# The scan's B and C rows: one-hot matmuls and copies replaced by a DRAM round trip with broadcast loads

**Trace summary.** One profiled execution on the slowest core, in us unless ns is written; L12 is line 12 of the kernel. 1 busy time (PEld: TensorE's weight loads), 2 busy tenths in 40 slices (PEclk: granted clock), 3 DMA queues, 4 the chain that ended last, 5 costly groups with the idle time before them and its releaser, 6 DMA issues. The chain is left out here.

```text
span 3035.5 us, 30755 instructions
## 1 busy us (share of the span) xinstructions
PE 2570.2 (85%) x9760; PEld 1410.9 (46%) x9760; DVE 1864.3 (61%) x3513; ACT 1342.4 (44%) x2832; POOL 934.0 (31%) x717
## 2 busy tenths in 40 slices
PE   3997989898988989888888988889898898889554
PEld 2554544454445544455444544455444554445212
DVE  3333468735795358844687357963597546874484
ACT  2343355443554345543554435543454335544331
POOL 0113334232342314333242323423142332424241
PEclk9898989898898989989898988989898898989755
DMA  6002000200002010020002000020100200010000
GB/s 267 28 15 82 22 21 15 75 15 32 21 15 75 12 36 22 9 81 26 21 15 66 24 32 21 15 75 12 36 22 8 82 26 21 15 54 32 4 0 4
DMA packets 34837, 110.25 MB, mean 36 GB/s; under 512 B 3168, under 2 KB 12384, under 8 KB 33760
## 3 DMA queue, kind: packets, MB, share of 16 engines
q1 hardware_dynamic: 34656, 108.08, 10.6%
HBM read 97.45 MB, written 10.62 MB: 36 GB/s over the span
## 5 line engine op out<-in xcount | busy, mean ns | idle before, releaser
L1314 POOL TENSOR_TENSOR work_b<-work_b 128x512 f32<-128x512 f32 x256 | 338.7, 1324 | 655.1 <-ACT work_b L807 364.8
L1346 POOL TENSOR_TENSOR work<-work 128x512 f32<-128x512 f32 x264 | 337.9, 1280 | 515.1 <-ACT work L919 486.9
L848 ACT ACTIVATE work<-bank,work 128x128 f32<-128x128 f32 (+3 forms) x512 | 266.5, 524 | 509.4 <-DVE work L1130 507.2
L571 PE MATMUL bank<-work 64*128 64x128 f32 (+3 forms) x1024 | 441.6, 513 | 27.4 <-ACT work L848 25.5
L1230 DVE TENSOR_TENSOR work<-work,bank 128x512 f32<-128x512 f32 x256 | 175.9, 687 | 452.9 <-PE bank L702 452.9
L1130 DVE TENSOR_REDUCE work<-bank 128x1 f32<-128x128 f32 (+3 forms) x512 | 234.0, 484 | 271.6 <-PE bank L572 268.9
L1029 DVE TENSOR_TENSOR_SCAN work_b<-work_b 128x512 f32<-128x512 f32 x256 | 331.2, 1294 | 40.9 <-ACT work_b L815 39.4
L403 PE MATMUL bank<-xT_h_a,workr 128*128 128x512 f32 x784 | 323.9, 413 | 0.0
L1322 POOL TENSOR_TENSOR work<-work 128x512 f32<-128x512 f32 x128 | 195.5, 1528 | 386.8 <-DVE work L1124 386.2
L915 ACT ACTIVATE work<-bank 128x512 f32<-128x512 f32 x264 | 157.5, 597 | 336.6 <-PE bank L403 336.4
L674 PE MATMUL bank<-work 128*128 128x512 f32 x528 | 296.3, 646 | 0.0
(11 more groups left out here) (206 smaller groups left out, 4287.2 us busy)
## 6 DMA issues: line engine op xcount, KB each, us to landing
workr<-wqk_split SPq DMA_DIRECT2D x64, 512.0 KB, 3.3
workr<-wg_low SPq DMA_DIRECT2D x24, 704.0 KB, 4.2
work<-in_wd SPq DMA_DIRECT2D x24, 704.0 KB, 4.2
workr<-wu_low SPq DMA_DIRECT2D x32, 512.0 KB, 3.6
wqk_split<-workr SPq DMA_DIRECT2D x16, 256.0 KB, 11.0
work<-in_wg SPq DMA_DIRECT2D x1, 2112.0 KB, 16.5
work<-in_wu SPq DMA_DIRECT2D x1, 2112.0 KB, 21.5
wg_low<-workr SPq DMA_DIRECT2D x2, 1056.0 KB, 4.1
```

What stands on the lines that cost most here:

```text
L571: mm(o, q_rot[r, p % 2, rows], k_rot[r, p % 2, 0:N], start=True, stop=False)
L848: ac(prob[:, n % 2, PROB_OFF[qb]:PROB_OFF[qb] + N], o[:, c0:c0 + N], ACT.Exp, bias=nmax[:, un % 8:un % 8 + 1], accum_out=rsum[:, un % 8:un ...
L1314: Q.tensor_tensor(dBu[:, m % 2, :], du[:, i, :], Bs[:, s % 2, :], ALU.mult).then_inc(sem["dBu_done"], 1)
L1346: Q.tensor_tensor(hid[:, j % NHID, :], sg[:, j % 2, :], su, ALU.mult).then_inc(sem["act1_done"], 1)
```

**Old kernel.**

- median of 3 runs: 3031.28 us (3030.76 to 3065.8)
- profiled execution: 3037.25 us, its span 3035.5 us, mean granted TensorE clock 0.902
- TensorE matmuls (PE) busy: 2570.2 us, 85%
- VectorE (DVE) busy: 1864.3 us, 61%
- ScalarE (ACT) busy: 1342.4 us, 44%
- GpSimd (POOL) busy: 934.0 us, 31%
- spread matmuls, L448: 264 in all, 177.6 us, mean 673 ns
- their copies on ScalarE, L807: 256 in all, 153.1 us, mean 598 ns
- load of 512 KB of weights from DRAM on the same queue (`wqk_split`): 64 in all, 3.3 us from issue to landing

**Computes.**

```python
ssm_in = x_conv @ W_xproj.T                      # 1 + 2*16 numbers for each token
dt_raw, B_ssm, C_ssm = ssm_in[..., :1], ssm_in[..., 1:17], ssm_in[..., 17:]
delta = softplus(dt_raw @ W_dt.T + b_dt)         # 256 channels
deltaA = exp(delta[..., None] * A)               # 16 states a channel
deltaB_u = delta[..., None] * B_ssm[:, :, None, :] * x_conv[..., None]
h = dA * h + dBu                                 # along the tokens
y = einsum('bds,bs->bd', h, c)                   # c: the token's row of C
```

**Patch.** The 32 rows of B and C are copied from PSUM to SBUF by VectorE once in a turn (32 x 512, into the space of the first `dBu` buffer, not yet in use), stored to DRAM by one transfer, and read back by 32 transfers, each of which writes one row to all 128 partitions (256 KB). Two buffers of B and two of C alternate as before. The transfers stand on SyncE's queue, two slots ahead of the first use of a row, among the loads of the attention weights, which before were all issued at the start of the turn as their buffers came free and now stand at every second head. The matmuls that spread the rows and ScalarE's copies are gone; the matmul for dt stays.

```diff
+        rows_out = dBu[0:2 * DS, 0, :]
+        bc_rows = nc.dram_tensor("bc_rows", (2 * DS, S), F32, kind="Internal").ap()
@@ sync
+                    def load_row(s, c):
+                        if s == 0 and not c:
+                            sp.wait_ge(sem["rows_kept"], 1)
+                            sp.dma_start(bc_rows, rows_out).then_inc(sem["rows_stored"], 16)
+                            sp.wait_ge(sem["rows_stored"], 16)
+                            sp.wait_ge(sem["conv_done"], NI)
+                        if s >= 2:
+                            sp.wait_ge(sem["hc_done" if c else "dBu_done"], NI * (s - 1))
+                        row = (DS if c else 0) + s
+                        sp.dma_start((Cs if c else Bs)[:, s % 2, :], bc_rows[row:row + 1, :].broadcast_to([P, S]))\
+                            .then_inc(sem[("C_in" if c else "B_in") + str(s % 2)], 16)
+
+                    def slot(k):
+                        if not B:
+                            return
+                        if k == 2:
+                            for s, c in ((0, 0), (0, 1), (1, 0), (1, 1)):
+                                load_row(s, c)
+                        s, odd = divmod(k - DECAY + 2, 2)
+                        if not odd and 2 <= s < DS:
+                            load_row(s, 0)
+                        s, odd = divmod(k - READ + 2, 2)
+                        if not odd and 2 <= s < DS:
+                            load_row(s, 1)
+                        load_wqk(0)
+                        load_wqk(1)
+                    for n in range(H):
+                        if A and n % 2 == 0 and 2 + n // 2 < NP:
+                            load_wqk(2 + n // 2)
+                        for k in range(3 * n, 3 * n + 3):
+                            slot(k)
@@ tensor
-                    def spread(m):
-                        if m == 0:
-                            pe.wait_ge(sem["xs_done"], NI)
-                        else:
-                            pe.wait_ge(sem["spread_kept"], m)
-                        spread_row(m // 2 + (DS if m % 2 else 0)).then_inc(sem["spread_made"], 1)
@@ scalar
-                            ac(dst[:, s % 2, :], bk[5][:, :], ACT.Copy).then_inc(sem["spread_kept"], 1)
@@ vector
+                            V.tensor_copy(rows_out, bk[7][0:2 * DS, :]).then_inc(sem["rows_kept"], 1)
-                            dve.wait_ge(sem["spread_kept"], 2 * s + 2)
+                            dve.wait_ge(sem[f"C_in{s % 2}"], 16 * (s // 2 + 1))
@@ gpsimd
-                            pool.wait_ge(sem["spread_kept"], 2 * s + 1)
+                            pool.wait_ge(sem[f"B_in{s % 2}"], 16 * (s // 2 + 1))
```

More of the change, by code:

```diff
@@ L315, in layers_kernel @@
             xz_made xin_done sz_done conv_done u_done xp_made bc_done dt_made xs_done sp_exp sp_w1 sp_ln delta_done
-            spread_made spread_kept dA_done dBu_done scan_done hc_done y_made y1_done y2_done out_made
+            rows_kept rows_stored B_in0 B_in1 C_in0 C_in1 dA_done dBu_done scan_done hc_done y_made y1_done y2_done out_made
             l2_made l2_exp l2_ask p2_ask p2_turned pT2_done up2_made relu_done p2_made h2_done down2_made""".split()
@@ L321, in layers_kernel @@
         SLOTS = 3 * H
-        SPREAD, DECAY, SCAN, READ, SUM = 7, 8, 9, 10, 11
+        DECAY, SCAN, READ, SUM = 8, 9, 10, 11
         SUMMED = 42
@@ L350, in _, with load_wqk @@
                 def _(sp):
+                    def load_row(s, c):
[21 more added lines that the diff above has]
+                            load_row(s, 1)
+                    def load_wqk(p):
+                        if p >= 2:
+                            sp.wait_ge(sem["proj_made"], 4 * (p - 1))
+                        sp.dma_start(wqk[:, p % 2, :, :].bitcast(F32), wqk_split[p]).then_inc(sem[f"wqk{p % 2}"], 16)
                     if A:
@@ L353, in _ @@
                             sp.dma_start(x0[:, :, :], x_src.rearrange("o (t p) d -> (o p) t d", p=P)).then_inc(sem["x_in_"], 16)
[L354 to L357, removed]
+                        load_wqk(0)
[5 more added lines that the diff above has]
+                            slot(k)
+                    if A:
                         def load_wu(c):
@@ L444, in xproj @@
                         last.then_inc(sem["xp_made"], 1)
-                    def spread_row(row):
-                        return mm(bk[5][:, :], pick_r[:, row:row + 1].broadcast_to([P, P]), bc_r[:, :], start=True, stop=True)
                     def spread_dt():
@@ L452, in spread_dt @@
                         pe.wait_ge(sem["bc_done"], 2)
-                        spread_row(2 * DS).then_inc(sem["dt_made"], 1)
-                    def spread(m):
-                        if m == 0:
-                            pe.wait_ge(sem["xs_done"], NI)
-                        else:
-                            pe.wait_ge(sem["spread_kept"], m)
-                        spread_row(m // 2 + (DS if m % 2 else 0)).then_inc(sem["spread_made"], 1)
+                        mm(bk[5][:, :], pick_r[:, 2 * DS:2 * DS + 1].broadcast_to([P, P]), bc_r[:, :], start=True, stop=True)\
+                            .then_inc(sem["dt_made"], 1)
                     def sum_states(s):
@@ L479, in slot @@
                             sum_states((k - SUM) // NI)
-                        if 0 <= k - SPREAD < NU:
-                            spread(k - SPREAD)
                     def out_proj():
                         pe.wait_ge(sem["y2_done"], NI)
-                        pe.wait_ge(sem["spread_kept"], NU)
                         wout = sm("wout").rearrange("p (i n) -> p i n", n=D)
```

**After the run.** The edit cost 1.1% of the run time.

The changed kernel took 3082.22 us (median of 14 runs, 3075.05 to 3095.96), the kernel before 3049.86 us in the 14 runs beside it (3030.76 to 3080.62). The ratio is 1.0111, with a 95% interval of 1.0081 to 1.0141: slower by 1.1%. The kernel before spreads over 1.6%; the median of its three runs shown ahead of the prediction (3031.28 us) and its profiled execution lie near the fast end, so the spans of the two profiled executions, 3035.5 and 3079.7 us, are 44 us apart where the medians are 32 us apart.

What follows compares the result with a forecast made beforehand. VectorE was taken as the only limit after the change: 3031 - 42 (middle turns) - 10 (last turn) + 5 (extra copies) = 2984 us, plus some 10 us for TensorE's clock, 2994 us; 8 times in 10 between 2950 and 3040 us.

Steps and rivals of the forecast that it cites:

- the clock term: Attention stage: fewer matmuls leave TensorE more gaps, so its clock may take back some 10 us, moving 2984 to 2994 us.
- VectorE becomes the only limit, and what can be won is its idle time.: Attention stage, seven middle turns: TensorE's 21 us aren't the gain; VectorE's idle time is, about 18.6 us in 146 us.
- A third to a half of VectorE's idle time goes: Middle turns' attention stage: score matmuls come sooner behind fewer others, saving 6 us a turn; 7 x 6 = 42 us.
- The last turn saves 10 us.: Last turn: VectorE's 0.62 us idle per state behind ScalarE's copy and decay goes; 16 x 0.6 = 10 us.
- The loads are hidden behind other work.: Row loads: 512 KB land in 3.3 us, a row is 256 KB, its buffer frees at least 6 us ahead.
- The start of the sum.: Whole kernel: 3031 us taken as the time before, from which gains and costs were counted.
- The rival named: Broadcast transfers: some 8 us or more each, GpSimd and VectorE wait; about 3110 us; slower by over 2% given 0.07.

**Why the prediction was wrong: the clock term was mis-sized.**

The main cause of the measured loss is TensorE's clock. The change takes 32 matmuls a turn out of a stage in which TensorE's clock goes back and forth between its two levels (2.4 and 1.2 GHz), and without them the lower level is granted for longer: 764 us instead of 595 us of the profiled span. VectorE then waits for TensorE's score matmuls: without these 32 matmuls, six slots of the scan with a stretch at half clock in them took 29.1 us, six slots at full clock 24.4 us. With nothing but these matmuls taken out of the kernel before, and no transfer added, it took 3082.46 us, as long as the changed kernel (3082.22 us; the kernel before 3049 us). With the matmuls put back into the changed kernel, their results unread, it took 3051.85 us. So added work that nobody uses made it 30 us faster, which waits, copies or transfers don't explain.

Point by point, each with what the prediction said ahead of it:

- **"VectorE becomes the only limit, and what can be won is its idle time."** Right where the clock is full: six slots (six scan steps) took 24.4 us instead of 25.2 us, so a turn with 32 steps could save 32 / 6 x 0.8 = 4 us, where 6 us were forecast. VectorE was then busy for 19.15 of 20 us.
- **A third to a half of VectorE's idle time goes, "since the score matmuls come sooner behind fewer others".** Wrong. What went was the wait for the decay, 4.3 us of a 146 us stretch. The wait for the score matmuls, 14.3 us of that stretch before, was 19.8 us in the same length of the changed kernel. At full clock it was about 0.65 us in six slots in both kernels (0.18 and 0.47 us before, 0.17 and 0.47 us after). Stretches at half clock held 4 us of the 14.3 us (one stretch) and 12 us of the 19.8 us (three stretches), so part of the idle time that was to be won was itself a price of the clock.
- **The last turn saves 10 us.** Too large. From first to last scan it took 88.7 us instead of 92.2 us, so 3.5 us were saved. The wait of 0.62 us a state for ScalarE vanished, but the scan that followed it grew from 1.60 to 1.90 us, as it now overlaps more of GpSimd's multiply, which was already running. The Trainium skill, "GPSIMD Engine Reference", section 2 (Architecture), says that GpSimd's physical SBUF read port is shared with VectorE; the scan's times of 1.21 us alone and 1.60 and 1.90 us behind a multiply that had started first agree with it, without showing that the port is the cause.
- **The loads are hidden behind other work.** Right. They landed in 3.3 us (median), and VectorE's scans had idle time of only 5.0 us before them in all of the span. With 28 of 32 loads a turn left out the time stayed at 3082.59 us.
- **TensorE's clock takes back some 10 us of the gain.** This is the step that failed. That the clock would take something back was right; the size was about six times too small. What it costs can be estimated from turns of one kernel: attention stages of the changed kernel took 193 us at a granted clock of 0.89 (2 x 0.11 x 193 = 42 us at half) and 199 us at 0.85 (60 us at half), so 6 / 18 = 0.33 us for each us at half clock. Over the seven stages the time at half clock went from 6 x 2 x 0.06 x 190 + 2 x 0.10 x 195 = 176 us to 4 x 60 + 3 x 42 = 366 us. That makes an estimated 190 x 0.33 = 63 us lost, against 7 x 4 = 28 us won: 35 us slower, where the stages measured 43 us (1376 against 1333).
- **The start of the sum.** 3031 us was taken as the time before. Over more runs that kernel took from 3030.76 to 3080.62 us (median 3049.86 us), and this spread goes with the clock as well: one run of 3031.0 us had a mean granted clock of 0.904, one of 3062.16 us 0.894. This explains 18 us of the distance between 2994 us and 3082 us; it doesn't change the comparison, which is of runs made side by side.
- **The rival named, broadcast transfers of some 8 us or more each,** was not the way in which it became slower: they took 3.3 us, and the kernel before with only its matmuls for the rows left out, which has none of these transfers, was as slow (3082.46 us).

Of the 88 us between forecast and measurement, some 53 us are thus the clock (63 instead of 10), 18 us the start of the sum, 14 us the gain in the middle turns (28 instead of 42) and 6 us the last turn; as estimates they add up to 91 us.

The warning was in the profile before. Of the seven equal attention stages six took 189 or 190 us at 0.94 and one 195 us at 0.90, without any difference in their instructions. So it could be suspected that the clock tips easily, and the price of it was there to be read: 5 us for 2 x 0.10 x 195 - 2 x 0.06 x 190 = 16 us at half clock.

What stays open is which property of the matmuls holds the clock up. The runs show that the changed kernel with 0, 16 and 32 of them a turn has a median clock of 0.8745, 0.886 and 0.892. They don't show what the chip counts, nor why the clock falls at one place of a stage and not at another.

**What to carry to other kernels.**

Here 172 us of work taken from TensorE, which was not the only limit, made the kernel 32 us slower. So look first at the granted clock of the stage, and ask how much of the idle time that you hope to win stands in stretches at half clock. If equal turns of one kernel already differ in clock and time, price a fall of the clock from those turns, and take it into the sum before the waits that are won. To tell a clock effect from a cost of what replaces the matmuls, delete only the matmuls from the old kernel, or put them back unread into the new one.

**What the runs showed of the hardware.**

- Unread matmuls made a kernel faster: 32 a turn took it from 3082 to 3052 us, 16 a turn to 3043 us.
- The clock fell from 2.4 to 1.2 GHz with TensorE counted as busy for 17.37 us of 20 (1552 to 1572 us of the changed kernel, the fall at about 1574.5) and no pause over 1.04 us ahead of the fall.
- In six slots of the scan with a stretch at half clock in them VectorE waited some 4.5 us longer for the score matmuls than at full clock, and the six took 29.1 us instead of 24.4 us.
- A load of one row of 2 KB to all 128 partitions (256 KB written) landed in 3.3 us in the median, as fast as the 512 KB weight load before the change (3.3 us); the weight load itself went from 3.3 to 4.7 us in the changed kernel, and with 28 of the 32 row loads a turn left out the kernel's time stayed the same (3082.59 against 3082.22 us).
- VectorE's scan of 128 x 512 took 1.21 us alone, and 1.60 or 1.90 us when GpSimd's multiply was already running: before, a multiply from 1562.17 to 1563.26 us beside a scan that began at 1562.73; after, one from 1559.77 to 1561.16 us beside a scan that began at 1560.34. Where the scan came first it kept its 1.21 us (at 1544.45 us in the changed kernel), and the multiply of GpSimd that began at 1544.61 us, beside it and VectorE's multiply behind it, took 2.13 us, where the same one took 1.26 us at 1552.14 us.
